# Reordering the opening of an attention stage: remainders of the tokens and the first pair's projections

**Trace summary.** One profiled execution on the slowest core, in us unless ns is written; L12 is line 12 of the kernel. 1 busy time (PEld: TensorE's weight loads), 2 busy tenths in 40 slices (PEclk: granted clock), 3 DMA queues, 4 the chain that ended last, 5 costly groups with the idle time before them and its releaser, 6 DMA issues. The chain is left out here.

```text
span 2083.3 us, 31783 instructions
## 1 busy us (share of the span) xinstructions
PE 1909.1 (92%) x10738; PEld 1120.1 (54%) x10738; DVE 1370.4 (66%) x1709; ACT 938.0 (45%) x1145; POOL 1270.1 (61%) x827
## 2 busy tenths in 40 slices
PE   6999999999999999999996999999579888888788
PEld 3555555555555555555554788887344444534344
DVE  5666565666666665656653344444389999999986
ACT  2454545445454545455543223322365546454323
POOL 1767677777777677777764222222066878778644
PEclk9999999999999999999997999999779999999999
DMA  2210111101010111101011112110324344344411
GB/s 95 97 46 32 44 38 43 45 30 45 30 45 30 45 35 45 45 30 45 30 57 62 46 60 91 51 55 5 116 99 149 133 163 141 122 146 167 152 70 61
DMA packets 49143, 148.20 MB, mean 71 GB/s; under 512 B 6274, under 2 KB 7042, under 8 KB 47684
## 3 DMA queue, kind: packets, MB, share of 16 engines
q1 hardware_dynamic: 49092, 147.55, 20.6%
HBM read 124.20 MB, written 23.33 MB: 71 GB/s over the span
## 5 line engine op out<-in xcount | busy, mean ns | idle before, releaser
L315 POOL TENSOR_TENSOR a_acc<-a_acc,a_e 128x1024 f32<-128x1024 f32 (+3 forms) x256 | 501.8, 1960 | 88.7 <-ACT a_e L373 76.7
L373 ACT ACTIVATE a_e<-a_ps 128x1024 f32<-128x1024 f32 (+3 forms) x384 | 345.8, 918 | 339.3 <-PE a_ps L489 184.9
L1569 POOL TENSOR_TENSOR m_hc<-m_hs,m_cs 128x1024 f32<-128x1024 f32 x128 | 302.1, 2368 | 156.4 <-DVE m_hs L1958 110.8
L504 PE MATMUL a_po<-a_e,a_v 128*64 128x512 f32 (+3 forms) x1536 | 334.6, 549 | 0.7 <-ACT a_e L373 0.5
L1958 DVE TENSOR_TENSOR_SCAN m_hs<-m_pa,m_pb 128x1024 f32<-128x1024 f32 x128 | 292.5, 2285 | 9.4 <-issue 3.6
L315 POOL TENSOR_TENSOR a_acc<-a_e 128x1024 f32<-128x1024 f32 x64 | 153.2, 2394 | 226.8 <-ACT a_e L373 226.8
L575 DVE TENSOR_REDUCE a_part<-a_ps 128x2 f32<-128x1024 f32 (+3 forms) x256 | 252.3, 1017 | 55.0 <-PE a_ps L458 54.9
L1818 PE MATMUL m_py<-m_hc,m_idf 128*128 128x512 f32 x512 | 246.0, 604 | 0.0
L1601 ACT ACTIVATE m_pa<-m_dt,m_av 128x1024 f32<-128x1024 f32 x128 | 144.4, 1145 | 143.4 <-DVE m_hs L1958 142.9
L504 PEld LDWEIGHTS a_po<-a_e,a_v 128*64 128x64 f32 x1536 | 95.8, 136 | 166.9 <-issue 109.9
L483 PE MATMUL a_ps<-a_qh,a_kh 64*128 64x512 f32 (+3 forms) x768 | 168.5, 435 | 5.3 <-DVE a_xl L551 5.2
(11 more groups left out here) (212 smaller groups left out, 3331.7 us busy)
## 6 DMA issues: line engine op xcount, KB each, us to landing
m_cs<-readout_rows SPq DMA_DIRECT2D x128, 512.0 KB, 3.7
a_xb<-in_xT SPq DMA_DIRECT2D x32, 512.0 KB, 4.1
attended<-a_ots SPq DMA_DIRECT2D x64, 256.0 KB, 2.0
f_ot<-attended SPq DMA_DIRECT2D x8, 2048.0 KB, 7.8
a_w<-in_wpk SPq DMA_DIRECT2D x32, 257.0 KB, 2.7
a_e<-in_xT SPq DMA_DIRECT2D x4, 512.0 KB, 8.1
f_xt<-in_x_tok SPq DMA_DIRECT2D x8, 256.0 KB, 7.6
f_raw<-in_w_hid SPq DMA_DIRECT2D x2, 1024.0 KB, 8.9
```

Of the source, the lines that this page charges most:

```text
L315: pool.tensor_tensor(acc[:, c, :, lo:BANK], before[:, :, lo:BANK], e[:, slot, :, lo:BANK], ALU.add).then_inc(add_done, 1)
L373: act.activation(e[:, slot, :, lo:BANK], ps[:, at, :, lo:BANK], ACT.Exp).then_inc(s_free, 1)
L504: m = pe.matmul(po[h * DK:(h + 1) * DK, lo:BANK], v[:, slot, j, h * DK:(h + 1) * DK], e[:, exp_no(0, c, j) % ESLOTS, h, lo:BANK], start=(j ...
L1569: pool.tensor_tensor(hc[:, s % HC, :], hs[:, s % HS, :], cs[:, s % CS, :], ALU.mult).then_inc(hc_done, 1)
```

**Old kernel.**

| | us |
|---|---|
| median of 3 runs | 2080.29 |
| lowest and highest | 2079.29, 2084.68 |
| profiled execution, its own time | 2085.13 |
| span of that execution | 2083.3 |

**Task.**

```python
q = (x @ Wq + bq).reshape(b, n, h, dk).transpose(0, 2, 1, 3)
k = (x @ Wk + bk).reshape(b, n, h, dk).transpose(0, 2, 1, 3)
v = (x @ Wv + bv).reshape(b, n, h, dv).transpose(0, 2, 1, 3)
scores = jnp.einsum('bhqd,bhkd->bhqk', q / jnp.sqrt(jnp.float32(dk)), k)
scores = jnp.where(allowed, scores, -jnp.inf)   # i < n/2: keys j < n/2; else j <= i
attn = jax.nn.softmax(scores, axis=-1)
out = jnp.einsum('bhqk,bhkd->bhqd', attn, v)
...
x = _layernorm(x + out @ Wo)                    # then the three other layers
```

**Patch.** The DVE computes the remainder of batch 0 before its constants instead of behind them, and TensorE waits for the constants only ahead of the first transposition. The four projections of pair 0 alternate between the banks `pj` and `po`. The steps "stage" 1 to 3 (the two parts of the tokens of batches 1 to 3) move from the end of START to the middle of it; ScalarE still writes the high parts, but GpSimd computes the remainders, and it counts them on a semaphore of its own. TensorE waits for them at the end of FIRST instead of the end of START, and ScalarE ahead of each of the first four exponentials instead of behind the last high part.

```diff
--- before.py
+++ after.py
@@ -80,12 +80,12 @@
             kind == "max" and (at[0] == 0 or at[1] < EARLY))
 
     MID = read(PAIR)
-    FIRST = [s for s in MID if s[1:2] != (-1,)]
+    FIRST = [s for s in MID if s[1:2] != (-1,)] + [("staged",)]
     LAST = [s for s in MID if not ahead(*s)]
     START = read("""
-        unit 0, unit 1, max 0 0, unit 2, max 0 1, unit 3, max 0 2, max 0 3, values 0, turn 0, max 1 0, values 1
-        max 1 1, max 1 2, max 1 3, max 1 4, max 1 5
-    """) + [("stage", b) for b in range(1, BATCH)]
+        unit 0, unit 1, max 0 0, unit 2, max 0 1, unit 3, stage 1, stage 2, stage 3, max 0 2, max 0 3, constants
+        values 0, turn 0, max 1 0, values 1, max 1 1, max 1 2, max 1 3, max 1 4, max 1 5
+    """)
     END = read("pv -1 6, pv -1 7, drain -1, sum -1, invert -1, scale -1")
 
 
@@ -202,6 +202,7 @@
         xin = [sem(f"a_xin{b}") for b in range(BATCH)]
         x_hi = sem("a_x_hi")
         x_lo = sem("a_x_lo")
+        staged = sem("a_staged")
         w_in = [sem(f"a_w_in{i}") for i in range(2)]
         xb_in = [sem(f"a_xb_in{i}") for i in range(2)]
         w_scaled = sem("a_w_scaled")
@@ -224,6 +225,10 @@
         sent = sem("a_sent")
 
         CONSTS = 5
+
+        def unit_bank(g, n):
+            return po if isinstance(g, int) and g == 0 and n % 2 else pj
+
         block = ctx.enter_context(nc.Block())
 
         def pairs(engine, steps):
@@ -301,6 +306,12 @@
                 pool.tensor_tensor(wl[:, slot, :], w[:, slot, 0:2 * P], wh[:, slot, :].bitcast(F32),
                                    ALU.subtract).then_inc(w_split, 1)
 
+            def tokens_lo(b):
+                cols = slice(b * CTX, (b + 1) * CTX)
+                pool.wait_ge(x_hi, b + 1)
+                pool.tensor_tensor(xl[:, cols], e[:, b].rearrange("p h q -> p (h q)"), xh[:, cols].bitcast(F32),
+                                   ALU.subtract).then_inc(staged, 1)
+
             def add(g, c, j):
 
                 lo = first_lo(c, j)
@@ -326,6 +337,8 @@
                 for kind, *at in items:
                     if kind == "score" and at[1] > 0:
                         add(g, *at)
+                    elif kind == "stage":
+                        tokens_lo(at[0])
                     elif kind == "scale":
                         scale(g + min(at[0], 0), at[0] % 2)
                     elif kind == "split" and (not isinstance(g, int) or g + 2 < ITERS):
@@ -342,8 +355,12 @@
                 act.wait_ge(xin[b], 16)
                 act.activation(xh[:, b * CTX:(b + 1) * CTX], e[:, b].rearrange("p h q -> p (h q)"),
                                ACT.Identity).then_inc(x_hi, 1)
-                if b == BATCH - 1:
-                    act.wait_ge(x_lo, BATCH)
+
+            def slot_unstaged(n):
+                if isinstance(n, int) and n == 0:
+                    act.wait_ge(x_lo, 1)
+                elif isinstance(n, int) and n < BATCH:
+                    act.wait_ge(staged, n)
 
             def project_hi(g, slot, n):
 
@@ -352,7 +369,7 @@
                 cols = slice(half * BANK, (half + 1) * BANK)
                 at = WBQ if query else WBK
                 act.wait_ge(pj_done, turn(is_job, g - 1, "unit", n) + 1)
-                act.activation((qh if query else kh)[:, slot, cols], pj[:, :], ACT.Identity,
+                act.activation((qh if query else kh)[:, slot, cols], unit_bank(g, n)[:, :], ACT.Identity,
                                bias=w[:, slot, at:at + 1]).then_inc(pj_hi, 1)
 
             def exponentials(g, c, j):
@@ -360,6 +377,7 @@
                 n = exp_no(g, c, j)
                 slot = exp_no(0, c, j) % ESLOTS
 
+                slot_unstaged(n)
                 if positive(n - ESLOTS + 1):
                     act.wait_ge(pv_done, n - ESLOTS + 1)
                     if c == 0:
@@ -413,13 +431,17 @@
                 cols = slice(WQ, WQ + P) if query else slice(WK, WK + P)
                 if n == 0:
                     pe.wait_ge(w_split, g + 1)
-                if positive(turn(is_job, g - 1, "unit", n)):
+                if isinstance(g, int) and g == 0:
+                    if n >= 2:
+                        pe.wait_ge(pj_free, n - 1)
+                else:
                     pe.wait_ge(pj_free, turn(is_job, g - 1, "unit", n))
+                dst = unit_bank(g, n)
                 at = (g // PAIRS) * CTX + half * BANK
                 hi, lo = (x[:, bass.ds(at, BANK)] for x in (xh, xl))
-                pe.matmul(pj[:, :], wh[:, slot, cols], hi, start=True, stop=False)
-                pe.matmul(pj[:, :], wh[:, slot, cols], lo, start=False, stop=False)
-                pe.matmul(pj[:, :], wl[:, slot, cols], hi, start=False, stop=True).then_inc(pj_done, 1)
+                pe.matmul(dst[:, :], wh[:, slot, cols], hi, start=True, stop=False)
+                pe.matmul(dst[:, :], wh[:, slot, cols], lo, start=False, stop=False)
+                pe.matmul(dst[:, :], wl[:, slot, cols], hi, start=False, stop=True).then_inc(pj_done, 1)
 
             def values(g, slot, half):
                 pe.wait_ge(xb_in[slot], 8 * (g - slot) + 16)
@@ -516,8 +538,11 @@
 
             def steps(g, slot, items):
                 for kind, *at in items:
-                    if kind == "stage":
-                        pe.wait_ge(x_lo, at[0] + 1)
+                    if kind == "staged":
+                        pe.wait_ge(staged, BATCH - 1)
+                    elif kind == "constants":
+                        pe.wait_ge(const_dve, CONSTS)
+                        pe.wait_ge(const_pool, 1)
                     elif kind == "unit":
                         project(g + 1, 1 - slot, at[0])
                     elif kind == "values":
@@ -539,8 +564,6 @@
                         sums(g + min(at[0], 0), at[0] % 2)
 
             pe.wait_ge(x_lo, 1)
-            pe.wait_ge(const_dve, CONSTS)
-            pe.wait_ge(const_pool, 1)
             pairs(pe, steps)
 
         @block.vector
@@ -558,7 +581,7 @@
                 at = WBQ if query else WBK
                 hi, lo = (qh, ql) if query else (kh, kl)
                 dve.wait_ge(pj_hi, UNITS * g + n + 1)
-                dve.scalar_tensor_tensor(lo[:, slot, cols], pj[:, :], w[:, slot, at:at + 1], hi[:, slot, cols].bitcast(F32),
+                dve.scalar_tensor_tensor(lo[:, slot, cols], unit_bank(g, n)[:, :], w[:, slot, at:at + 1], hi[:, slot, cols].bitcast(F32),
                                          ALU.add, ALU.subtract).then_inc(pj_free, 1)
 
             def values(g, slot, half):
@@ -600,9 +623,7 @@
 
             def steps(g, slot, items):
                 for kind, *at in items:
-                    if kind == "stage":
-                        tokens_lo(at[0])
-                    elif kind == "unit":
+                    if kind == "unit":
                         project_lo(g + 1, 1 - slot, at[0])
                     elif kind == "values":
                         values(g + 1, 1 - slot, at[0])
@@ -615,6 +636,7 @@
                     elif kind == "invert":
                         invert(g + min(at[0], 0), at[0] % 2)
 
+            tokens_lo(0)
             dve.memset(nmc[:, :, :, :], 0.0).then_inc(const_dve, 1)
             dve.memset(acc[:, 0, 0, 0:P], 0.0).then_inc(const_dve, 1)
             dve.wait_ge(const_in, 48)
@@ -622,7 +644,6 @@
             dve.tensor_reduce(col[:, :], pk[:, :], AX.X, ALU.add).then_inc(const_dve, 1)
             dve.wait_ge(const_dve, 4)
             dve.tensor_scalar(onr[:, :], acc[:, 0, 0, 0:P], col[:, :], None, ALU.add).then_inc(const_dve, 1)
-            tokens_lo(0)
             pairs(dve, steps)
```

**Estimate beforehand.** TensorE was taken as the bound almost throughout, waiting only in the opening. The start and banks (4.4 us) and the gap (5.2) gave 9.6 us at the first score, nearly all reaching the end: 2070 us, range 2065 to 2077.

**After the run.** The kernel needs nearly the same time, 0.49% less.

| | before | after |
|---|---|---|
| median, us (6 runs each) | 2082.07 | 2071.33 |
| lowest and highest | 2079.29, 2084.68 | 2069.83, 2073.98 |
| span of the profiled execution | 2083.3 | 2072.0 |

Ratio 0.9951, 95% interval [0.9938, 0.9963]: 10.7 us less (4.9 / 1000 of 2082 is 10.2; the medians differ by 10.74).

What follows compares the result with a forecast made beforehand.

Steps and rivals of the forecast that it cites:

- The gap of 5.22 us goes: Ahead of the first score: TensorE's 5.22 us wait, while the DVE does three remainders in 3.49 us, disappears.
- GpSimd does the remainders in time: Opening: on GpSimd the three remainders take 2.9 us each and end near 27, before the score at 28.
- The first projection near 7.9: Opening: with batch 0's remainder ahead of the DVE's constants, the first projection starts near 7.9 instead of 9.84, 1.9 us.
- The two banks, 2.5 us: Opening projections: the second runs under the first's evacuation; last remainder ends near 18.3, not 22.63; 4.4 us with first term.
- Short durations sooner without the gap, up to 2 us: After the opening: without the gap TensorE's matmuls may reach short durations sooner, adding up to 2 us; run-to-run scatter is similar.
- The rival forecast: Late stretches: granted clock falls in one more, costing about 15 us and giving 2085 us; no separate chance stated.

**Why the prediction was right, and which of its steps were not.**

**The main cause.** The kernel is 10.7 us faster (ratio 0.9951 [0.9938, 0.9963]; forecast 2070, measured 2071.33) because TensorE's first score starts 8.79 us earlier, at 28.87 instead of 37.66, and TensorE is full from there until the last pair of heads, so that nothing absorbs the lead: the first store leaves 9.68 us earlier and one at 1033 us still 9.57. Most of it is the removed wait for the three token remainders, which was 5.22 us long. With only these moved to GpSimd the kernel took 2073.99 against 2082.46, 8.5 us less (ratio 0.9967 [0.9949, 0.9985]); with only the early start and the two banks it took 2080.10, 2.4 less (0.9983 [0.9973, 0.9993]).

**How near the number is, is partly luck.** The forecast subtracted 9.6 us and a little more from a median of 2080.29; over six runs the kernel before has 2082.07. Of the sum's terms the start was taken 1.5 us too large, the banks 0.4 and the gap 0.3 too small. The lead of the first score fell 0.8 us short of the forecast, and 1.9 us that the first score does not explain (10.7 less 8.79) made up for it.

**The gap of 5.22 us goes: right.** With the remainders moved alone, the first score came at 32.14 instead of 37.66 (5.52 us, 0.3 more than the gap; the first score now starts while the matmul ahead of it is still under way, and in that execution the matmuls of the last maxima were short).

**GpSimd does the remainders in time: right, with a size that was off.** The forecast took 2.9 us each, four times a subtraction of 256 columns; they took 2.33 each (6.98 for three) and ended at 26.54, 2.3 us before the score. It also mattered that it was GpSimd: with the remainders in the same place but on the DVE, the time was 2076.02, 4.7 us more than the change, for the DVE's maxima lead the chain there. They were pushed back by 3.72 us, and the first score by 3.67.

**The first projection near 7.9: wrong.** This term, the remainder of batch 0 done before the DVE's constants, was taken as 1.9 us and measured 0.38. The forecast let GpSimd's split end at 7.84 as before, as though the DVE's work beside it were free. It is not. With the DVE's subtraction running from 6.20 to 7.43, GpSimd's one-column scaling started at 6.33 and ended at 7.48 (1.15 us, 0.19 in the kernel before), and the next one took 0.84 instead of 0.40 beside the DVE's cast. The split ended at 9.32. When the DVE was made to wait for the split, the split ended at 8.02, but then the remainder came behind it, and the first projection started at 9.34: neither of the two orders gives more than 0.5 of the 1.9 us. An order in which the DVE's cast waits too was not tried; the second scaling lost 0.44 us beside it, so by an estimate that order would gain up to 0.4 us more. The Trainium skill, page "SBUF — State Buffer", section "Who interferes with whom", says that a DVE instruction with two SBUF inputs contends with a GpSimd one that reads SBUF, and that the one that issues later waits out the whole of the other; the trace agrees, for the scaling ended 0.05 us after the DVE's operation.

**The two banks, 2.5 us: right in mechanism, somewhat small.** The four projections of the first pair alternate between two PSUM banks. The last remainder of the projections started 3.31 us earlier (18.57 instead of 21.88), of which 0.38 is the start, so that the banks gave 2.93. The start and the banks together were 4.4 in the forecast and 3.31 in the trace, 1.1 less; the gap gave 0.26 beyond its 5.22. The two make the difference between the forecast's 9.6 us and the 8.79 of the first score. The banks were not run by themselves: their 2.93 us is read from the trace.

**Short durations sooner without the gap, up to 2 us: possible, but not shown for the change itself.** TensorE's matmuls of 512 columns run 0.43 us apart in the opening (the level of 1.2 GHz) and 0.23 later (near that of 2.4). In the profiled executions the change gained 0.9 us between the first score and the first store (33.8 us instead of 34.7). The removed gap can't be credited with it: two kernels that kept the whole gap, one with only the early start and the two banks and one with only the early start, took 34.0 and 33.9. Two other comparisons show that standing still matters. With ten matmuls put into the kernel before, while it still waited for the DVE, the score ran at once at 0.50 instead of 0.80, the stretch took 32.5 us, and the ratio was 0.9984 [0.9972, 0.9996]. And where the opening had already reached the short durations, the kernel without the gap kept them (the one with only the remainders moved, 32.5 us), while one with the gap lost them (0.45 us for 384 columns ahead of it, 0.80 for 512 behind). In the change the opening was still at the long durations when the scores began, so neither applies to its profile. The Trainium skill, page "TensorE: Matmul & The Clock Gate", section "What's actually happening", says that the number of matmuls at the lower clock varies between runs of one kernel. Only single profiles of different kernels were read here, and they agree in that the same opening ran at either level.

**What stays open.** The 0.9 us between the first score and the first store stay without a shown cause. The profiled spans differ by 11.3 us and the first stores by 9.7, which leaves 1.6. Of these 0.66 us is at the head of the gated layer, where 64 matmuls took 9.28 us instead of 9.94. The remaining 1 us lies in later stages that the change does not touch, and is less than the scatter of the runs (2069.83 to 2073.98 after); its cause was not looked for.

**The rival forecast,** one more late stretch at a lower granted clock (2085 us), did not occur: the page after shows 7 tenths in two slices and 8 in one, where before there are three at 7, and a mean clock of 0.972 beside 0.970.

**What to carry to other kernels.**

In a kernel whose bottleneck engine is full from some point on, the time by which that point comes earlier can reach the end almost whole, as 9.68 us at the first store were still 9.57 at the 58th here: read the opening as a chain of its own, find the wait ahead of the first full stretch, and move its work to an engine that idles there, not merely to another place on the one that leads the chain. When work is moved so that the DVE and GpSimd overlap, don't take durations from a trace in which they did not; a small GpSimd operation beside a DVE subtraction took six times as long. A wait just ahead of a long run of matmuls costs its length, and it can also cost slower matmuls after it: filling the wait with matmuls gave 2.2 us here. One profile of each kernel can't tell such a gain from chance, so compare kernels with and without the wait before crediting it.

**What the runs showed of the hardware.**

- The DVE and GpSimd held each other up in several pairs of operations. GpSimd's 128x1 scaling took 0.19 us alone, and 1.15 to 1.23 in four traces when started just behind a DVE subtraction of two SBUF operands (1.23 us). The DVE's cast of the masks took 1.13 us in the kernel before, where GpSimd's subtraction had started 0.01 us ahead of it and took 0.72; with the cast ahead by 0.01 us, in the kernel with the filled gap, the cast took 0.56 and the subtraction 1.13. The three remainders on GpSimd, beside DVE maxima that read PSUM, took 2.33 us each, near the 2.37 and 2.41 of two additions of that size on GpSimd in the same trace. The row of the cast in the kernel before:

```profile
7.13 1.13 DVE L621 CAST a_mkb<-a_mkf 128x768 bf16<-128x768 f32 x1 [5.86 <-DMA a_pick<-in_pick]
```

- TensorE's durations fell back within one execution: 0.45 us for 384 columns ahead of a wait of 5.58 us, 0.80 for 512 right behind it. With the wait filled with matmuls, the score behind it ran at 0.50. The granted clock reads 1.00 at either level, as here after the change, in one stretch at the long and one at the short durations (columns: busy time of PE, PEld, DVE, ACT and POOL, then the granted clock, the DMA share and GB/s):

```profile
24.00:28.00 4.00, 3.85 (x24) 2.81 (x23) 2.92 (x4) 0.00 (x0) 2.54 (x2) 1.00 0.14 18
34.00:38.00 4.00, 3.98 (x22) 1.94 (x22) 3.41 (x5) 2.63 (x3) 2.45 (x2) 1.00 0.00 0
```
